# Loads of x by buckets issued by the sync engine instead of ACT, in a graph layer on one core

### What does this kernel compute?

```python
edge_index_t = jnp.stack([src, dst], axis=1)
h = jnp.maximum(_layernorm(x, axis=-1), 0.0)
gathered = h[edge_index_t[:, 1]]
concated = jnp.concatenate([gathered, edge_attr_64], axis=-1)
aggregated = segment_sum(concated, edge_index_t[:, 0], num_segments=6250)
return x + aggregated @ kernel + bias
```

### What does the change do?

The two issues that load x by buckets move from ACT to the sync engine, behind its 25 stores of zeros and ahead of its stores of hw, with the same wait on `ln_centred`. ACT goes from its squares straight to the copies of the turned lists.

```diff
                 sp.dma_start(bins[at:at + ZONE_U * P, :].rearrange("(p u) c -> p (u c)", u=ZONE_U),
                              zeros[:, :]).then_inc(zeroed, 16)
+            sp.wait_ge(ln_centred, 2)
+            for p0, p1 in ((0, WIDE), (WIDE, HALF)):
+                sp.dma_start(xb_rows[p0:p1, :, :], x_by_bucket[p0:p1, :, :]).then_inc(xb_in, 16)
             hw_blocks = hw_dram.rearrange("(p b) f -> p b f", p=P)
             at = STORE_AT * GROUP * 2
             sp.wait_ge(hw_kept, STORE_AT)
...
                 nc.scalar.square(ln_sq[:, b0:b1, :], ln[:, b0:b1, :]).then_inc(ln_squared, 1)
-            for p0, p1 in ((0, WIDE), (WIDE, HALF)):
-                act.dma_start(xb_rows[p0:p1, :, :], x_by_bucket[p0:p1, :, :]).then_inc(xb_in, 16)
```

### What does the profiler show before the change?

One profiled execution on the slowest core, in us unless ns is written; L12 is line 12 of the kernel. 1 busy time (PEld: TensorE's weight loads), 2 busy tenths in 40 slices (PEclk: granted clock), 3 DMA queues, 4 the chain that ended last, 5 costly groups with the idle time before them and its releaser, 6 DMA issues.

```text
span 1874.3 us, 50229 instructions
## 1 busy us (share of the span) xinstructions
PE 1485.4 (79%) x14699; PEld 1430.5 (76%) x14699; DVE 1445.5 (77%) x2225; ACT 1028.7 (55%) x2554; POOL 812.4 (43%) x826
## 2 busy tenths in 40 slices
PE   1689989999998999999999899856566666666666
PEld 1489988989898898898889899846556665666666
DVE  4877766777776777777677777759999999999997
ACT  2156666666666666666666666643344333344432
POOL 2067766777776677676677767630000000000000
PEclk8889999999999999999999999968898898888888
DMA  9133433334333333343333333342222223333220
GB/s 267 44 94 118 120 113 111 116 118 119 122 118 108 109 119 122 109 119 119 111 123 114 118 118 118 113 163 76 103 107 114 114 114 114 114 114 114 112 114 4
DMA packets 95403, 213.43 MB, mean 114 GB/s; under 512 B 31938, under 2 KB 50734, under 8 KB 91864
## 3 DMA queue, kind: packets, MB, share of 16 engines
q1 hardware_dynamic: 53976, 131.61, 22.8%
q0 software_dynamic: 37632, 78.32, 11.9%
q10 hardware_dynamic: 3778, 3.27, 0.8%
HBM read 124.16 MB, written 88.97 MB: 114 GB/s over the span
## 4 chain that ended last, share of the span: by engine, by line
PE 78%; issue 16%; DVE 3%; DMA 1%; ACTq 1%; ACT 0%; POOL 0%; DVEq 0%; SPq 0%
PE ps L1071 30%; PE ps L1090 21%; PE ps L1059 21%; PE ps L1040 2%; PE ps L1042 1%; PE ps L1029 1%; PE ps L1027 1%; DVE shared L736 1%; ACTq L585 1%; DMA xpart<-in_x_dram 1%; DMA shared<-bins 0%; DVE shared L892 0%; PE ps L977 0%; PE ps L1001 0%; DVE shared L745 0%
## 5 line engine op out<-in xcount | busy, mean ns | idle before, releaser
L539 POOL DMA_INDIRECT bins<-turn_t,to_row x784 | 799.5, 1020 | 368.7 <-ACT turn_t L651 221.2
L1071 PE MATMUL ps<-w_rows,turn_t 128*128 128x65 f32 x4704 | 595.4, 277 | 100.2 <-issue 100.2
L1071 PEld LDWEIGHTS ps<-w_rows,turn_t 128*128 128x128 f32 x4704 | 562.8, 194 | 121.0 <-issue 120.7
L1090 PE MATMUL ps<-shared 128*128 128x192 bf16 x3900 | 401.2, 273 | 217.0 <-issue 201.5
L1090 PEld LDWEIGHTS ps<-shared 128*128 128x128 bf16 x3900 | 377.8, 109 | 240.2 <-issue 231.1
L641 ACT COPY turn_t<-ps 128x354 f32<-128x354 f32 x784 | 364.5, 465 | 138.6 <-PE ps L1059 138.4
L1059 PE MATMUL ps<-picks,z 128*128 128x177 bf16 x4704 | 425.0, 247 | 0.6 <-issue 0.6
L1059 PEld LDWEIGHTS ps<-picks,z 128*128 128x128 bf16 x4704 | 388.7, 99 | 2.3 <-issue 1.3
L651 ACT COPY turn_t<-ps 128x195 f32<-128x195 f32 x784 | 240.2, 340 | 226.5 <-PE ps L1071 224.3
L892 DVE TENSOR_TENSOR shared<-iota_node,keys 128x6656 bf16<-128x6656 bf16 x75 | 271.6, 3621 | 51.9 <-ACT keys L671 51.9
L665 ACT CAST shared<-shared 128x1664 bf16<-128x1664 f32 x75 | 119.2, 1589 | 290.6 <-DVE shared L903 290.6
(11 more groups left out here) (131 smaller groups left out, 876.6 us busy)
## 6 DMA issues: line engine op xcount, KB each, us to landing
shared<-bins SPq DMA_DIRECT2D x25, 2535.0 KB, 9.1
attr_in<-in_edge_attr_dram SPq DMA_DIRECT2D x195, 256.0 KB
bins<-turn_t,to_row POOLq DMA_INDIRECT x784
bins<-zeros SPq DMA_DIRECT2D x25, 292.5 KB, 14.2
w_rows<-hw_dram SPq DMA_DIRECT2D x196, 15.8 KB
xpart<-in_x_dram ACTq DMA_DIRECT2D x1, 1400.0 KB
out_dram<-xpart SPq DMA_DIRECT2D x25, 56.0 KB
hw_dram<-shared SPq DMA_DIRECT2D x1, 1280.0 KB, 4.5
```

What stands on the lines that cost most here:

```text
L539: nc.gpsimd.indirect_dma_start(out=bins[:, :], out_offset=bass.IndirectOffsetOnAxis(ap=to_row[b][:, q:q + 1], axis=0), in_=y[b][q], in_off ...
L1071: last = nc.tensor.matmul(ps_y[q][:, k * EDGE_W:(k + 1) * EDGE_W], zt[q][:, k, :], w_rows[b][:, :], start=True, stop=True)
L1090: last = nc.tensor.matmul(ps_sum[b][:, h, :], node_hot[k][:, u // 2, h * P:(h + 1) * P, u % 2], hml[k][:, u, :], start=k == 0 and u == 0, ...
```

### What were the times without the change?

| what | value |
|---|---|
| measured time, median of 3 runs (range) | 1872.31 us (1869.94 to 1879.92) |
| the profiled execution: its time, its span | 1876.11 us, 1874.3 us |
| mean granted TensorE clock | 0.927 |
| busy share PE, DVE, ACT, POOL | 79%, 77%, 55%, 43% |
| chain that ended last | PE 78%, issue 16%, DVE 3%, DMA 1%, ACTq 1% |
| transposes of the edge lists on PE, L961, second group | start 20.63 us, 4.18 us long |
| add of the bias on DVE, L852 | start 101.2 us, 3.49 us long |

### What happened to the run time?

New time over old: 0.9925, so faster.

The changed kernel took 1862.46 us (median of 6 runs, 1856.42 to 1867.95) against 1878.27 us for the kernel before, measured again beside it (median of 6 runs, 1869.94 to 1879.92). The ratio is 0.9925, with a 95% interval of 0.9898 to 0.9952: about 14.1 us less (0.0075 x 1878.27), as between the means of these runs (1862.33 and 1876.35 us); the medians lie 15.8 us apart. The profiled execution took 1862.37 us with a span of 1860.4 us, 13.9 us under the 1874.3 us of before.

What follows compares the result with a forecast made beforehand. The prediction took the prologue to be bound by DVE idling for ACT's copies, held behind the second load issue. With the loop unchanged and nothing given back, 1872.3 - 14 = 1858 us, range 1852 to 1865.

Steps and rivals of the forecast that it cites:

- The gain of 14 us: Prologue: DVE's step after the variance starts near 25.6 instead of 39.62 us, 14 us less on the path.
- ACT's copies would be done in time: Prologue: ACT, free at 21.38 us, copies tab_src in 2.77 us, done about when DVE ends the variance.
- The sync engine would have room: Prologue: sync engine free near 52 us, first store of hw near 62 us, some 10 us of slack.
- The transfers would be the same: Prologue: same bytes moved; DMA engines go slack within 45 to 55 us, share 0.36, before hw is stored.
- The way to end slower: Loop: TensorE clock 1.3% lower, PE's 78% of the chain grows 19 us, about 1877 us; chance of slower 0.03.
- The level: Whole kernel: starting time of 1872.3 us, from which 14 us were taken to reach 1858 us.

### Why was the prediction right?

**The main cause.** ACT's sequencer was held for 16.29 us by the second issue of the load by buckets, and behind it stood the copies of the turned lists, on which DVE and with it the whole prologue waited. With the issues elsewhere DVE's first step on the lists starts at 25.09 us instead of 39.62 us, and the loop's first multiply at 81.45 instead of 95.97 us. A pause of 15.02 us of squares put on ACT at that place, with the transfers left as the change has them, put the first multiply back to 96.21 us and brought the time back (ratio to the kernel before 0.9986, interval 0.9963 to 1.0008). Issuing the load from ACT, but behind the copies, kept the gain (0.9926, interval 0.9899 to 0.9952, against 0.9925 with the change).

**The gain of 14 us.** The forecast took it as the idle time of DVE ahead of its first step on the lists, 14.03 us, and not as the 16.29 us of the issue nor as its 15.31 us on the chain of waits. That was right: ACT's copies start 15.86 us sooner (20.88 instead of 36.74 us), but DVE is then busy with the variance until 25.18 us (25.00 + 0.18). The step came 14.53 us sooner. Of the half microsecond beyond the 14.03 us, 0.41 us comes from the first load of x, for which DVE waited until 14.19 instead of 14.60 us; the rest is that the step now starts 0.09 us ahead of the recorded end of the variance. The two starts, before the change and after it:

```profile
14.60 1.62 DVE L706 TENSOR_REDUCE ln_m<-xpart 128x22 f32<-128x1408 f32 x1 [5.23 <-DMA xpart<-in_x_dram]
```

```profile
14.19 1.62 DVE L707 TENSOR_REDUCE ln_m<-xpart 128x22 f32<-128x1408 f32 x1 [5.25 <-DMA xpart<-in_x_dram]
```

That load lies ahead of the changed code, and its time differs from run to run: in the other three profiles without the delay the step started at 25.30, 25.98 and 25.26 us.

**ACT's copies would be done in time.** The forecast had them done about when DVE ends the variance, even if PE's transposes held the second one up. They ended at 23.70 us (20.88 + 2.82), 1.39 us before DVE needed them. PE's transposes did not hold them up: the first copy follows ACT's squares with no gap.

**The sync engine would have room.** The forecast was that it is free near 52 us, its next duty, the first store of hw, comes near 62 us, and some 10 us of slack remain. It was free at 48.42 us, mostly because its issues of zeros took 21.65 us in place of 24.83 us, and hw was stored at 61.40 us; 13.0 us of waiting remained. With the load cut to one bucket the engine was held 1.82 instead of 16.04 us, and the loop's first multiply came no sooner (81.61 against 81.45 us; ratio to the kernel before 0.9917, 0.9886 to 0.9949).

**The transfers would be the same.** The forecast had the same bytes moved and the DMA engines slack within the stretch from 45 to 55 us. In bytes that was right, but not in time. Before, the DMA share of that stretch was 0.36. Two stretches of the changed kernel (bounds, length, busy of PE, PEld, DVE, ACT and POOL with counts, granted TensorE clock, DMA share, GB/s):

```profile
45.00:55.00 10.00, 8.19 (x52) 6.03 (x51) 10.00 (x5) 1.07 (x2) 0.00 (x0) 1.00 0.77 149
55.00:75.00 20.00, 11.34 (x87) 9.49 (x86) 11.25 (x19) 7.03 (x16) 0.22 (x1) 0.84 0.21 82
```

The DMA engines were busy about 4.1 us longer in the first of them (10 x (0.77 - 0.36)). The forecast did not see that; it cost nothing, since the store of hw came only at 61.40 us, and with the load cut to one bucket, when that share was 0.00, it came no sooner (61.56 us). The Trainium skill ("DMA: Bandwidth & Descriptors", section "Issuing engines are not separate DMA queues") says that transfers started by different engines end up on the same 16 DMA engines, and that spreading them over engines saves only the sequencer's issue time. The runs agree in that the load gained as much in ACT's queue, behind the copies, as in the sync engine's (0.9926 and 0.9925). The page calls that time usually small beside the transfer. Here the issue held ACT's sequencer for 16.29 us, and the gain came from there.

**The way to end slower did not happen.** A granted clock 1.3% lower in the loop would have cost 19 us. It was 0.97 in the loop of both profiles, and PE was busy there for 1046.97 us before and 1047.12 us after. Nor did the clock make the gain: over whole runs the granted clock was 0.930 on average with the change (six runs), 0.931 with the kernel before (17 runs beside the experiments) and 0.930 with the paused kernel (nine runs), which lost the gain. The loop's own length moved between 1160.53 and 1172.07 us over the profiles of five kernels that do not differ in it, which is what the range was for.

**The level.** The forecast of 1858 us subtracted 14 us from a median of three runs, 1872.31 us. The same kernel measured 1878.27 us over six runs and 1877.25 us over 17 on another occasion; 14 us less than these is 1864 and 1863 us, and 1862.46 us was measured. The difference was right, and the 4.5 us between forecast and time come from the starting level. That the range of 1852 to 1865 us held owes something to luck: the level of three runs was 6 us low, and from the level of six the same 14 us end at 1864 us, 1 us inside the upper bound.

### What carries over to other kernels?

Where the chain of waits runs through an engine's issue of a transfer, look at what stands behind that issue in the engine's order, and price the change by the idle time of whoever waits for that work, not by the length of the issue. Then move the issue to where the engine has nothing to do: another engine in slack did it here, and so did a later place on the same engine. The issue that holds need not be the large one: here it was a small one behind a large one in the same queue, and with the two put on two queues neither held.

### What did the runs show of the hardware that was not expected?

- The issue of 112 partitions (1,400 KB) took 0.36 us and that of 13 partitions (162.5 KB) behind it in the same queue 16.29 us. Given the whole load, the second issue of the pair was held 15.28 us on the sync engine and 18.26 us later on ACT. Without the first ahead of it in its queue the same 13 partitions took 1.31 us, though 25 stores of zeros were ahead. So the hold is not the making of the small transfer's own pieces. The Trainium skill ("Perfetto Trace Analysis", section "What "DMA-bound" means") reads such a slice on the sequencer's track as the generation of descriptors; for this one the 1.31 us speak against that. Nor did the second issue wait until the first one's transfer was through, which was the guess before these runs. When the hold of 16.29 us ended at 36.69 us, ACT's queue had moved 0.68 MB of the load and had 0.92 MB to go, most of it the large transfer's; with the load issued from ACT behind the copies it was 0.71 and 0.89 MB at 44.09 us. What room in the queue ends the hold was not tried.

ACT's queue in the kernel before (q10: packets, MB, share of 16 engines), from 20 to 36.69 us and from there to 60 us:

```profile
q10 hardware_dynamic: 1322, 0.68, 20.0%
```

```profile
q10 hardware_dynamic: 1832, 0.92, 17.8%
```

The minima and maxima of the issues by tile (durations in ns, lowest, median, highest), the change first, then the load kept on ACT behind the copies:

```profile
L409 SPq DMA_DIRECT2D xpart<-in_x_dram x2: 718/7996/15275, 32.4 to 33.1; - x2
```

```profile
L594 ACTq DMA_DIRECT2D xpart<-in_x_dram x2: 358/9311/18264, 25.4 to 25.8; - x2
```

- From 30 to 37 us the changed kernel was granted a TensorE clock of 0.50, the lower of its two levels (1.2 GHz), after PE had idled from 24.77 us for 9.82 us; the kernel with the load later on ACT was granted 1.00 (2.4 GHz) in that stretch, after PE had idled from 25.47 us for 9.33 us. The loop's first multiply came at 81.45 and 81.67 us: DVE, busy for 6.97 of the 7 us in both, sets the pace there, and the level cost nothing. The stretch in the changed kernel and in the other (columns as in the stretches above):

```profile
30.00:37.00 7.00, 2.41 (x8) 1.50 (x9) 6.97 (x4) 0.00 (x0) 0.00 (x0) 0.50 1.05 291
```

```profile
30.00:37.00 7.00, 2.20 (x7) 1.44 (x8) 6.97 (x4) 0.00 (x0) 0.00 (x0) 1.00 1.10 298
```
